# Sixteen full-array products ahead of each pair's first max scores in an attention stage

## The diff under test

Before the first unit of each pair TensorE runs 16 more products. Each multiplies the bf16 identity (128 x 128) with 512 columns of the key operand and writes the first half of the bank that the unit's own max scores then overwrite. Nothing reads their results. They come behind the waits for the operands and for the bank.

```diff
+    ident_b = res["ident_b"]
...
+        WARM = 16
...
                 if u % UNITS == 1 and p >= 1:
                     pe.wait_ge(max_lo_ready, p)
+                if u % UNITS == 0:
+                    warm(u, slot)
                 for half in range(2):
...
+            def warm(u, slot):
+
+                for _ in range(WARM):
+                    pe.matmul(ps_max[u % 2][:, 0:512], ident_b[:], k_op[slot][:, 0:512], start=True, stop=True)
```

## What the kernel has to compute

```python
q = q.reshape(B, N, H, 2, HD)          # B, N, H, HD = 2, 1024, 16, 4
...
def sdpa(qi, ki):
    s = jnp.einsum('bnhd,bmhd->bhnm', qi, ki) * scale
    p = jax.nn.softmax(s, axis=-1)
    return jnp.einsum('bhnm,bmhe->bhne', p, v)
a1 = sdpa(q[:, :, :, 0], k[:, :, :, 0])
a2 = sdpa(q[:, :, :, 1], k[:, :, :, 1])
o = a1 - lam * a2
```

## Baseline

| what | before |
|---|---|
| median of 3 runs | 3451.49 us (3449.6 to 3457.61) |
| profiled execution | 3433.34 us, span 3431.3 us |
| busy over the span | PE 2946.7, DVE 2495.2, ACT 2108.7, POOL 1296.3 us |
| attention stage, 100 to 940 us of the span, with the 20 us behind it | PE 773.52, DVE 616.68, ACT 544.74 us busy of 860 us |
| stretches of 20 us in it with a granted clock of 0.9 or more | 180-220, 420-460, 500-540, 660-700, 740-760, 800-840, 880-900 us |

### Profiler output for the unedited kernel

The page is one execution under the profiler, slowest core; times in us unless marked ns, Lnnn a source line. Parts: engine busy times, 40 slices in busy tenths (PEclk is TensorE's granted clock), DMA queues, the critical chain, the costliest instruction groups (busy, mean ns, idle before and its releaser), DMA issues. The chain is left out here.

```text
span 3431.3 us, 71394 instructions
## 1 busy us (share of the span) xinstructions
PE 2946.7 (86%) x27180; PEld 1709.1 (50%) x27180; DVE 2495.2 (73%) x3167; ACT 2108.7 (61%) x3047; POOL 1296.3 (38%) x859
## 2 busy tenths in 40 slices
PE   5899989988866888888888888888888888779997
PEld 3122222222254555555555555555555555558886
DVE  3777787777425878787878878787878787646654
ACT  2466676666614777777777778786878777611111
POOL 1000000000005757576757556675757575500000
PEclk7575586787657999999999999999999999989998
DMA  3010000000001000100010001001000000000001
GB/s 130 15 26 20 20 21 25 21 25 22 7 2 57 8 7 8 38 9 7 13 33 9 7 13 33 7 8 29 18 6 8 20 8 6 6 25 1 0 0 31
DMA packets 58242, 64.23 MB, mean 19 GB/s; under 512 B 26534, under 2 KB 40756, under 8 KB 57140
## 3 DMA queue, kind: packets, MB, share of 16 engines
q1 hardware_dynamic: 57172, 60.59, 6.5%
q10 hardware_dynamic: 864, 0.79, 0.1%
HBM read 36.69 MB, written 7.34 MB: 13 GB/s over the span
## 5 line engine op out<-in xcount | busy, mean ns | idle before, releaser
L858 DVE TENSOR_REDUCE a_minus_max<-a_ps_max 128x1 f32<-128x1024 f32 x512 | 616.8, 1223 | 197.9 <-PE a_ps_max L777 193.9
L757 ACT ACTIVATE a_expT<-a_ps_scoresT 128x512 f32<-128x512 f32 (+1 forms) x683 | 531.1, 809 | 324.9 <-PE a_ps_scoresT L796 323.2
L810 PE MATMUL a_ps_out<-a_expT,v_aug 128*32 128x256 f32 x4096 | 460.0, 535 | 25.8 <-ACT a_outT L746 25.5
L1153 POOL TENSOR_TENSOR b_turned_q<-b_rot_q,b_turned_q 128x1024 f32<-128x1024 f32 x96 | 227.5, 2370 | 369.3 <-DVE b_turned_q L1516 369.3
L500 POOL MEMSET j_eps<- 128x1 f32 x1 | 0.1, 98 | 869.4 <-POOLq L635 869.4
L796 PE MATMUL a_ps_scoresT<-a_q_op,a_k_op 26*128 26x512 bf16 x1024 | 305.0, 513 | 27.2 <-ACT a_expT L757 26.2
L1424 PE MATMUL b_psD<-b_w_qkv,b_xs 128*128 (+1 forms) x384 | 213.1, 643 | 129.3 <-ACT b_outT L1264 129.3
L1251 ACT ACTIVATE b_kT<-b_psD 64x512 f32<-64x512 f32 x384 | 227.1, 591 | 131.4 <-PE b_psD L1341 124.4
L777 PE MATMUL a_ps_max<-a_k_op,a_q_op 24*128 24x512 bf16 x1024 | 264.5, 514 | 42.3 <-DMA a_k_op<-terms_k 14.2
L1585 DVE STREAM_TRANSPOSE b_probsT<-b_probs 32x512 f32<-32x512 f32 x384 | 265.6, 692 | 9.0
L1380 PE MATMUL b_psS<-b_kT,b_qT 128*32 128x128 f32 x6144 | 208.6, 277 | 55.3 <-ACT b_kT L1251 48.5
(11 more groups left out here) (293 smaller groups left out, 6104.6 us busy)
## 6 DMA issues: line engine op xcount, KB each, us to landing
b_v_edge<-b_v SPq DMA_DIRECT2D x96, 128.0 KB
b_w_qkv<-L_ffn_Wqkv SPq DMA_DIRECT2D x6, 1536.0 KB
a_q_op<-terms_q SPq DMA_DIRECT2D x128, 48.0 KB
a_k_op<-terms_k SPq DMA_DIRECT2D x128, 48.0 KB
joined<-a_outT SPq DMA_DIRECT2D x256, 16.0 KB
b_w_o<-L_ffn_Wo SPq DMA_DIRECT2D x6, 512.0 KB
a_q_op<-a_max_hi SPq DMA_DIRECT2D x128, 2.0 KB
a_q_op<-a_max_lo SPq DMA_DIRECT2D x128, 2.0 KB
```

The source lines that it names most:

```text
L757: act.activation(expT[:, to:to + 512 * size], ps_scoresT[:, at:at + 512 * size], ACT.Exp, scale=SCALE_A).then_inc(exp_ready, 1)
L810: last_mm = pe.matmul(ps_out[lo:lo + 32, 256 * part:256 * part + 256], v_aug[:, b * T8 + kt, head, :], expT[:, at:at + 256], start=(kt == ...
L858: dve.tensor_reduce(minus_max[p % 2][:, at:at + 1], ps_max[u % 2][:], AX.X, ALU.max, negate=True).then_inc(max_taken, 1)
L1153: pool.tensor_tensor(turned[:], rot[:], turned[:], ALU.add).then_inc(added, 1)
```

## Timing with the edit

New time over old: 1.0135, so slower.

| what | before | changed |
|---|---|---|
| median, with all runs of the first comparison | 3456.81 us (10 runs, 3445.73 to 3500.16) | 3504.8 us (10 runs, 3500.24 to 3514.53) |
| ratio of the runs | | 1.0135, 95% interval 1.0106 to 1.0164 |
| profiled execution | 3433.34 us, span 3431.3 us | 3522.02 us, span 3520.3 us |
| granted clock, 100 us to the last row turn (900, 983 us) | 0.68 | 0.85 |

The change makes the kernel slower by about 1.35%, some 48 us. This ratio, like those of the last experiment, leaves out executions more than 1.5% above the fastest of the same kernel (here one of the kernel before, 3500.16 us). The two profiled executions lie 89 us apart because that of before was quicker than all ten of its timed runs, and that of the changed kernel slower than all ten of its own.

The account below looks back on a forecast made before the run. It took TensorE as the bound at the lower clock, VectorE at the upper; three pairs summed to 78.2 us (26.1 a pair against 26.2), plus some 6 us ahead of the first unit: 3,458 us, range 3,385 to 3,550.

Parts of the forecast that it names:

- the likeliest case: Whole kernel: the products raise the clock, the gap drops it every third pair; near no change, with a little loss.
- the sum itself: Attention stage: three pairs at 78.2 us, 26.1 us a pair, against a mean of 26.2 us before.
- the 6 us of the products ahead of the very first pair: Ahead of the very first unit: the products add some 6 us with nothing to gain.
- The price of a set: The 16 products ahead of a pair: 3.5 us at full clock, 7 at half, about 6 if started at half.
- VectorE hides 0.7 us of it: During the products VectorE has one more bank to reduce, hiding some 0.7 us; 2.8 us of products counted at full clock.
- The pace at the full clock: Attention stage at clock 1.00: 35 VectorE instructions in 40 us, 18 a pair, so 20.6 us a pair, limited by VectorE.
- The sum for three pairs: Attention stage: 61.8 us, two times 2.8, about 6, 3.1 and 1.7 us make 78.2 us.
- the hidden time: The some 0.7 us of each set of products that VectorE's reduction of one more bank was to hide.
- all terms of the lower clock: Every third pair: about 6 us of products starting at half, 3.1 for the half pair before, 1.7 of gap.
- The lower pace: Attention stage at clock 0.50: 27 VectorE instructions in 40 us, so about 26.7 us a pair, bound by TensorE.
- One fall in three pairs: The clock falls where TensorE idles 1.73 us for the output copy, about every third pair.

Follow-up runs that it names:

- the last experiment: Against the kernel before: 4 products ahead of each pair in place of 16, 3442.04 us (0.9958); and the changed kernel again unaltered, 3515.94 us (1.0153).

## Afterwards

### Why the prediction was right in its direction and wrong in its size

**The main cause.** Sixteen products ahead of each pair's first max scores take 3.63 us at the full clock, and all of it stands on the path: a pair without a fall of the clock went from 21.7 us to 25.4 us. What the higher clock gave back was less, and so the kernel went from 3456.81 to 3504.8 us. The next table counts from the first turn of a pair's maxima to a row to the last, 31 pairs, in one profiled execution of each kernel. A second one with 16 products gave 870.6 us; the row without products is from a quick execution of the kernel before.

| products | a pair at the full clock, us | 31 of these | measured | lost to the lower clock and its gaps |
|---|---|---|---|---|
| none | 21.7 | 673 | 800 | 127 |
| 4 | 22.8 | 707 | 796 | 89 |
| 8 | 23.7 | 735 | 790 | 55 |
| 16 | 25.4 | 787 | 871 | 84 |

The last column is the difference of the two before it. Sixteen products cost 787 - 673 = 114 us and gave back 127 - 84 = 43 us: 71 us worse. The timed medians are only 48 us apart, so against a median execution of the kernel before more came back than these 43 us, and still less than was paid. Eight cost 62 us and gave back 72 us. With 8 the timed kernel took 3438 us, with 16 it took 3505 and 3516 us, and the kernel before 3457 to 3513 us in the medians of three comparisons.

**The direction.** The prediction held a small loss for the likeliest case: the products would raise the clock, it would fall again, and gain and cost would about cancel (3,458 us, against 3,451 us). Measured were 3504.8 us, a loss of 48 us. The sign was in part luck: the sum itself gave 26.1 us a pair against 26.2 before, the loss forecast was the 6 us of the products ahead of the very first pair, and faster had a chance of 0.38 against 0.48.

**That the products raise the clock held.** The granted clock of the stage went from 0.68 to 0.85. The same products over 24 rows of the array, with the same columns, left it at 0.51 and the kernel at 3720 us. The Trainium skill (TensorE: Matmul & The Clock Gate, What's actually happening) says that the clock is set by how busy TensorE has been recently. With busy as the profile counts it, this case does not agree: with the 24-row products TensorE was busy 57.77 us of 60 and had half the clock.

**The price of a set was nearly right.** 3.5 us were taken from the rows for 16 products at the full clock, 3.63 us were measured; 7 us were taken for a set wholly at half, and the set over 24 rows, at half throughout, took 7.0 us; about 6 us were taken for a set that starts at half, and 3.9 to 6.1 us were measured in the 16 sets of 32 that did not run wholly at the full clock. The Trainium skill (TensorE: Matmul & The Clock Gate, Back-to-back issue gap) gives about 216 ns for an isolated step of 512 columns, which would be an estimate of 3.46 us for 16, and about 131 ns in a sustained stream, an estimate of 2.1 us. The trace bears out the first and not the second: one product took 379 ns, and 15 steps of 217 ns and one such product make the 3.63 us.

**That VectorE hides 0.7 us of it failed.** It was to reduce a bank meanwhile. It did, and then stood idle 3.23 us; the whole pair lost 3.7 us, and not 2.8. In two pairs of three that makes the sum 1.8 us too small. Behind the products the turn of the maxima, VectorE's two small row operations and TensorE's wait for them (0.81 us, against 0.55 and 0.70 us in two pairs of the kernel before) follow in the same order, so nothing there takes up the rest.

**The pace at the full clock was read too fast, and that is the largest miss of the sum.** The prediction counted 35 VectorE instructions in 40 us, 18 to a pair, and so had 20.6 us a pair. Between two turns at the full clock it is 21.7 us. The sum for three pairs, 78.2 us, starts from three such pairs and is compared with a measured mean of the kernel before, so all 3.3 us of the error stay in the forecast. Measured were 84.3 us for three pairs: of the 6.1 us between, the pace is 3.3, the hidden time 1.8, and all terms of the lower clock together 1.0 (11.8 us, against 6 + 3.1 + 1.7 = 10.8). The lower pace was read too fast as well: 26.7 us, where whole pairs of the kernel before take about 28.4 us (27.8 to 29.5).

**One fall in three pairs failed for 16 products.** The prediction put the fall at the 1.73 us in which TensorE waits for the output copy, and two pairs of three at the full clock throughout. A fall is where two matmuls of the max scores go from 0.39 us to 0.60 us. In the kernel before all six falls between 180 and 900 us come within 2 us of that wait, and with 8 products nine of the ten between 200 and 900 us do. With 16 products there are 19 falls between the first turn and the last: six at that wait, seven at a wait of 0.68 us for the same copy, five some 4 to 6 us behind a set of products, and one at a wait for a DMA. So only one pair in three took 25.4 us; of the other two, one took 30 to 34 us, and the other 25.4 to 29.1 us. That the terms of the lower clock still came out only 1.0 us short is luck: the falls are more, and a set that starts at half the clock costs less than 6 us in most cases. Two experiments agree that the wait of 1.73 us is not the only place: with sets of 16 in every third pair only, the clock fell 4 to 5 us behind four of the eleven and the kernel took 3497 us; with 8 products in the wait itself, the clock outlived it and fell some 9 us later, behind the row turn. Three pairs took 82 to 88 us once the first three had passed.

**What stays open.** Why a set of products is followed by a fall in some pairs and not in others, why the clock falls more often with 16 products than with 8 (19 times and 12 between the first turn and the last), and why the clock of the kernel before comes back after 27 us in some stretches and 197 us in others, no run here settles. How long the clock stays down differs much from one execution to the next: the kernel before ran from 3395 to 3529 us, with a mean clock from 0.91 down to 0.83. Against its quicker executions the loss is larger than 1.35%, and its slowest take as long as the changed kernel. Over all 34 timed runs of the kernel before the median is 3479 us, and over all 16 of the changed one 3506 us, 0.8% more.

### What to carry to other kernels

Products that only raise the clock were paid in full here, where TensorE feeds an engine that runs nearly back to back. So size them by what the clock returns: 16 in each pair lost, and 8 about paid for themselves. Read the length of a unit of work from one of its marks to the next in the trace, not from counts in a stretch, and do it at each clock. The cheapest place found for such products is a gap in which TensorE waits anyway: with 8 of them put there in every third pair, the pair that holds them took 21.7 us, like one without, and the kernel 3408 us (3404 to 3427 in four runs), while only one of the 34 runs of the kernel before was under 3427 us.

### What the runs showed of the hardware that was not expected

- An unbroken run of matmuls over 24 rows did not raise TensorE's clock: it stayed at 0.50, the lower of its two levels (1.2 GHz), with TensorE busy 57.77 us of 60. The same columns over 128 rows raised it to 1.00 (2.4 GHz) by the end of a set.
- More of them did not hold the clock better: the mean from 100 us to the last turn was 0.85 with 16 products in each pair, and 0.90 from 100 to 900 us with 8.
- The clock can make one unchanged kernel vary by 4% on one core: 3394.8 to 3529.01 us in seven runs.
